# Window attention: relative logits shifted by predicated copies, the sum of the exponentials begun on GpSimd

## The chip, the cores and the metric

The kernel runs on one core of a Trainium2 chip. The metric is the device time of one execution in microseconds (us), as the median of several runs. The core's engines run side by side and meet through semaphores: TensorE (PE, with PEld for its weight loads), VectorE (DVE), ScalarE (ACT), GpSimd (POOL) and SyncE (SP), which issues the DMAs.

## What is computed

The input `x` has the shape 2 x 128 x 256 x 256. Two layers follow each other, each on the group-normalised input and added back to it. The first is attention in windows of 8 x 8 queries with 12 x 12 keys, four heads of 32 channels; the second a 3 x 3 convolution of 128 to 128 channels. The change is in the first, whose core is:

```python
attn = jnp.einsum('bnd,bmd->bnm', q * SCALE, k)
attn = attn + rel_pos_emb(q, rel_height, rel_width) + FIXED_MASK
attn = jax.nn.softmax(attn, axis=-1)
out = jnp.einsum('bnm,bmd->bnd', attn, v)
```

The fixed mask leaves a query only the keys of the same parity in both axes, so each window falls into four independent problems of 4 x 4 queries and 6 x 6 keys. `rel_pos_emb` multiplies each query by nine relative vectors for each axis (4 + 6 - 1) and then reads, for the query at position y, the six products that begin at 3 - y. That shift by 0 to 3 places is what the change works on; the sum of the softmax is the other.

## The kernel before

Three phases follow each other. The first loads and normalises the weights and takes the moments of the first image. The second is the attention, the third the convolution (untouched by the change).

The attention works through 128 units (strips of 8 rows by half a width), each of 16 windows in four groups of four windows, 512 groups in all. One group has eight pairs of a score tile: 128 partitions (two of the four parities, four heads, 16 queries) by eight pairs of 36 keys, 288 elements a partition (`NS = PAIRS * KN`). Beside each pair's 36 scores in PSUM stand the 2 x 9 products with the relative vectors (`KR = 54`), made by the same matmul (L595).

Every engine runs a loop `body(u, s, slot, on)` over the units and in it over the four groups g, with `n = 4u + g`; the order inside is written out by hand, and each engine works strictly in that order. The parts of one body belong to different groups: `on(n - 1, GT)` guards the part that works on the group before, `on(n - 2, GT)` that on the one before that. Semaphores count the groups done: `sem["max_done"] >= n` means that the maxima of groups 0 to n - 1 are there.

The steps of a group that the change touches, in the order of the data:

- PE L595: scores and relative products into `ps_s[g % 2]`. It waits for L699 of two groups before, which reads the same bank (`s2_done`).
- DVE L677: copies the 18 products of each pair to `rel`.
- POOL L884, twice: multiplies six runs of four neighbouring products by the 0/1 table `shift`, into `prod` (192 elements an axis).
- DVE L668: adds each run of four, so the one product that the partition's shift picks out is left, into `brel` (96 elements).
- POOL L868: adds both axes' six values to 36 per pair, `erel`.
- DVE L699: scores plus `erel` into `scores`; DVE L705: the maximum of each pair.
- POOL L891: subtracts the maximum. ACT L796: the exponential.
- DVE L672: the sum of each pair's 36 exponentials, `ssum`; DVE L683: its reciprocal.
- POOL L875: multiplies by the reciprocal into `d`, which PE transposes (L548) and multiplies with the values (L622).

Between these, DVE adds the projected output to the input (L692), spreads the queries over the heads (L726) and takes statistics (L718, L733, L742); POOL prepares the low halves of the next units' input (L900, L902); ACT evicts PSUM and normalises rows. In DVE's body stand L668, L672, L677, L683, L692, L699, L705, then L718, L726, L733 and L742; in POOL's L868, L875, L884 twice, L891, L900, L902.

Of the kernel before, what the change touches and what calls it, by code (L numbers as in the profile page):

```python
# [5 lines left out]
F32 = mybir.dt.float32  # L6
F16 = mybir.dt.float16
U32 = mybir.dt.uint32
ALU = mybir.AluOpType
# [17 lines left out]
RN = QS + KS - 1  # L27
# [59 lines left out]
def conv_preact_program(nc, x_in, wqkv_in, wout_in, rel_in, wconv_in, bias_in, ident_in, gsum_in,  # L87
                        shift_in, edge_in, own_head_in, x1_dram, out):
    with ExitStack() as ctx:
# [9 lines left out]
        gsum = sb("gsum", 128, F32)  # L99
        shift = sb("shift", 2 * QS, F32)  # L100
        own_head = sb("own_head", HEADS, F32)
# [175 lines left out]
        with ExitStack() as pa:  # L277
# [16 lines left out]
            with nc.Block() as block:  # L294
                @block.sync
                def _(sp):
                    sp.dma_start(raw[:, 0:3 * C], wqkv_in).then_inc(w_loaded, 16)
                    sp.dma_start(raw[:, 3 * C:3 * C + 2 * RN], rel_in).then_inc(w_loaded, 16)
                    sp.dma_start(raw[:, SPANS[1][0]:SPANS[1][1]], wout_in).then_inc(w_loaded, 16)
                    sp.dma_start(raw[:, SPANS[2][0]:SPANS[2][1]], wconv_in).then_inc(w_loaded, 16)  # L300
                    sp.dma_start(bias[:], bias_in).then_inc(w_loaded, 16)
                    sp.dma_start(ident[:], ident_in).then_inc(w_loaded, 16)
                    sp.dma_start(gsum[:], gsum_in).then_inc(w_loaded, 16)
                    sp.dma_start(shift[:], shift_in).then_inc(w_loaded, 16)
# [84 lines left out]
        with ExitStack() as pb:  # L389
            names = ("zf_done", "zh_done", "zl_done", "q_mm", "k_mm", "kf_done", "qb_done", "s_mm", "rel_out", "prod_done",  # L390
                     "b_done", "e_done", "s2_done", "max_done", "sub_done", "exp_done", "sum_done", "rcp_done",
# [14 lines left out]
            NS = PAIRS * KN  # L406
            rel = sb("rel", 2 * PAIRS * 2 * RN, F32, pb)
            prod = sb("prod", 2 * PAIRS * KS * QS, F32, pb)
            brel = sb("brel", 2 * PAIRS * KS, F32, pb)
# [3 lines left out]
            ssum = sb("ssum", 2 * PAIRS, F32, pb)  # L413
            srcp = sb("srcp", 2 * PAIRS, F32, pb)
            pt = sb("pt", 2 * 1024, F32, pb)
# [227 lines left out]
            def _(dve):  # L643
# [10 lines left out]
                link = [linker(dve, gn_sem[b]["step_done"]) for b in range(B)]  # L654

                def body(u, s, slot, on):
                    h = slot % 2
                    for g in range(GROUPS):
# [5 lines left out]
                        by_pair = lambda t, b: view(t, 0, 128, b * NS, [[KN, PAIRS], [1, KN]])  # L664
                        if on(n - 1, GT):

                            dve.wait_ge(sem["prod_done"], n)
                            dve.tensor_reduce(brel[:], view(prod, 0, 128, 0, [[QS, 2 * PAIRS * KS], [1, QS]]),  # L668
                                              AX.X, ALU.add).then_inc(sem["b_done"], 1)
                        if on(n - 2, GT):  # L670
                            dve.wait_ge(sem["exp_done"], n - 1)
                            dve.tensor_reduce(ssum[:, n8], by_pair(sp_, b0), AX.X, ALU.add  # L672
                                              ).then_inc(sem["sum_done"], 1)
                        if on(n, GT):
                            dve.wait_ge(sem["s_mm"], n + 1)
                            need(dve, sem["prod_done"], n - 1)
                            dve.tensor_copy(view(rel, 0, 128, b0 * PAIRS * 2 * RN, [[2 * RN, PAIRS], [1, 2 * RN]]),  # L677
                                            view(ps_s[g % 2], 0, 128, KN, [[KR, PAIRS], [1, 2 * RN]])
                                            ).then_inc(sem["rel_out"], 1)
                        if on(n - 2, GT):  # L680
                            dve.wait_ge(sem["sum_done"], n - 1)
                            need(dve, sem["norm_done"], n - 3)
                            dve.reciprocal(srcp[:, n8], ssum[:, n8]).then_inc(sem["rcp_done"], 1)  # L683
                        if on(u - 2 if g else u - 3, UNITS):

                            xu, xp, xh = (u - 2, g - 1, h) if g else (u - 3, PAR - 1, 1 - h)
                            if xp == 0:
# [170 lines left out]
            def _(pool):  # L858
                def body(u, s, slot, on):
                    h = slot % 2  # L860
                    for g in range(GROUPS):
                        n = u * GROUPS + g
                        b0, b1 = g % 2, 1 - g % 2
                        if on(n - 1, GT):

                            pool.wait_ge(sem["b_done"], n)
                            need(pool, sem["s2_done"], n - 1)
                            pool.tensor_tensor(view(erel, 0, 128, 0, [[KN, PAIRS], [KS, KS], [1, KS]]),  # L868
                                               view(brel, 0, 128, 0, [[KS, PAIRS], [0, KS], [1, KS]]),
                                               view(brel, 0, 128, PAIRS * KS, [[KS, PAIRS], [1, KS], [0, KS]]),  # L870
                                               ALU.add).then_inc(sem["e_done"], 1)
                        if on(n - 2, GT):
                            pool.wait_ge(sem["rcp_done"], n - 1)
# [4 lines left out]
                                               ).then_inc(sem["norm_done"], 1)  # L878
                        if on(n, GT):
                            pool.wait_ge(sem["rel_out"], n + 1)  # L880
                            need(pool, sem["b_done"], n)
                            for ax in range(2):

                                last = pool.tensor_tensor(  # L884
                                    view(prod, 0, 128, ax * PAIRS * KS * QS, [[KS * QS, PAIRS], [QS, KS], [1, QS]]),
                                    view(rel, 0, 128, b0 * PAIRS * 2 * RN + ax * RN, [[2 * RN, PAIRS], [1, KS], [1, QS]]),
                                    view(shift, 0, 128, ax * QS, [[0, PAIRS], [0, KS], [1, QS]]), ALU.mult)
                            last.then_inc(sem["prod_done"], 1)
                        if on(n - 1, GT):
                            pool.wait_ge(sem["max_done"], n)  # L890
                            pool.tensor_tensor(view(sp_, 0, 128, b1 * NS, [[KN, PAIRS], [1, KN]]),  # L891
                                               view(sp_, 0, 128, b1 * NS, [[KN, PAIRS], [1, KN]]),
                                               view(smax, 0, 128, b1 * PAIRS, [[1, PAIRS], [0, KN]]),
                                               ALU.subtract).then_inc(sem["sub_done"], 1)
                        v, p, vslot = (u + 2, g - 1, slot + 2) if g else (u + 1, PAR - 1, slot + 1)
# [268 lines left out]
```

## Time and profile before

| what | value |
|---|---|
| median of 3 runs | 3522.76 us (3522.46 to 3523.82) |
| the profiled execution | 3521.84 us |
| its span, first to last instruction | 3520.1 us |
| granted TensorE clock, mean | 0.991 |
| busy: PE, DVE, ACT, POOL | 93%, 94%, 80%, 75% |
| DMA | 431.58 MB, mean 123 GB/s |

The profile is of one execution, and its own time stands beside the median of the runs. A busy share is the time in which an engine had an instruction at work, over the whole span. It says nothing of which wait ends last in a stage; that is read from the rows in order of time. The start of a row is in us from the span's start, and idle time ahead of an instruction stands in square brackets with what ended it.

### The profile page before, as it was taken

The page shows a single profiled execution, that of the slowest core. Times are in us where ns is not written, and L with a number is a line of the kernel's source. Part 1 is how long each engine was busy: PE and PEld are TensorE (multiplying, and loading weights), DVE is VectorE, ACT ScalarE, POOL GpSimd, SP SyncE. Part 2 cuts the span into 40 slices and gives each one's busy share as a digit, 9 for nine tenths or more (in the row PEclk, how much of TensorE's full clock was granted, in tenths as well). Part 3 has the DMA queues.
Part 4 walks back from the last instruction along what each step waited for, and adds up shares of the span by engine and source line. Part 5 has one row for each costly group of instructions (what it writes and reads, how often), then busy time and mean ns, then how long its engine had stood idle before and what let it go on. Part 6 is the DMA issues. An engine that isn't in the chain of part 4 may idle for free. (4 is left out here: it accounts for less than half of the span.)

```text
span 3520.1 us, 135736 instructions
## 1 busy us (share of the span) xinstructions
PE 3280.4 (93%) x55822; PEld 2222.0 (63%) x55822; DVE 3314.1 (94%) x5655; ACT 2810.3 (80%) x4951; POOL 2643.7 (75%) x3839
## 2 busy tenths in 40 slices
PE   0699999999999999899999999999699999999999
PEld 0477777777777777677777777777244444444444
DVE  9799999999999999999999999999799888888887
ACT  0788888888888889799999999998667777777774
POOL 1688888888888878788888888888556665656664
PEclk9999999999999999999999999999799999999999
DMA  9334433443344333233333333332433443434332
GB/s 401 105 108 120 123 117 108 120 123 117 107 121 123 111 87 93 75 93 93 93 93 93 93 93 93 93 92 71 161 135 147 154 156 148 150 150 158 150 147 86
DMA packets 433702, 431.58 MB, mean 123 GB/s; under 512 B 10176, under 2 KB 406336, under 8 KB 414656
## 3 DMA queue, kind: packets, MB, share of 16 engines
q1 hardware_dynamic: 433088, 422.91, 37.3%
q8 instruction: 444, 7.27, 0.9%
q14 instruction: 170, 1.39, 0.1%
HBM read 288.39 MB, written 134.48 MB: 120 GB/s over the span
## 5 line engine op out<-in xcount | busy, mean ns | idle before, releaser
L1117 POOL TENSOR_TENSOR sb_tf<-sb_cf 128x1024 f32<-128x1024 f32 x256 | 610.1, 2384 | 416.0 <-DVE sb_tl L1098 386.7
L595 PEld LDWEIGHTS ps_s<-sb_kf,sb_qb 128*64 128x64 f32 x16384 | 523.5, 138 | 186.0 <-issue 111.0
L726 DVE TENSOR_TENSOR sb_qb<-ps_q,sb_own_head 128x1024 f32<-128x1024 f32 x512 | 621.0, 1213 | 10.5 <-PE ps_q L532 10.1
L1003 PE MATMUL ps_c<-sb_th,sb_wc_h 128*128 128x512 f16 x1536 | 586.2, 382 | 23.6 <-DVE sb_tl L1098 23.6
L595 PE MATMUL ps_s<-sb_kf,sb_qb 128*64 128x54 f32 x16384 | 592.0, 225 | 14.2 <-issue 9.0
L868 POOL TENSOR_TENSOR sb_erel<-sb_brel 128x288 f32<-128x288 f32 x512 | 351.3, 686 | 315.3 <-DVE sb_brel L668 272.9
L1003 PE MATMUL ps_c<-sb_th,sb_wc_l 128*128 128x512 f16 x1536 | 585.3, 381 | 0.0
L1003 PE MATMUL ps_c<-sb_tl,sb_wc_h 128*128 128x512 f16 x1536 | 585.1, 381 | 0.0
L884 POOL TENSOR_TENSOR sb_prod<-sb_rel,sb_shift 128x192 f32<-128x192 f32 x1024 | 502.8, 512 | 1.4 <-DVE sb_rel L677 1.4
L1032 ACT CAST sb_th<-sb_tf 128x1024 f16<-128x1024 f32 x256 | 263.9, 1043 | 274.5 <-POOL sb_tf L1117 273.4
L1098 DVE TENSOR_TENSOR sb_tl<-sb_tf,sb_th 128x1024 f16<-128x1024 f32 x256 | 424.6, 1659 | 17.1 <-ACT sb_th L1032 17.1
L605 PE MATMUL ps_v<-sb_wq_h,sb_zz 128*64 128x128 f16 (+1 forms) x8192 | 434.0, 220 | 1.9 <-issue 1.7
L902 POOL TENSOR_TENSOR sb_zz<-sb_zf,sb_zz 128x264 f16<-128x264 f32 (+1 forms) x512 | 376.3, 735 | 78.6 <-ACT sb_zz L851 78.6
L1088 DVE SCALAR_TENSOR_TENSOR sb_oc<-ps_c,sb_wscale,sb_oc 128x1024 f32<-128x1024 f32 x256 | 322.5, 1280 | 80.7 <-PE ps_c L1003 80.4
L796 ACT ACTIVATE sb_scores<-sb_scores,sb_alpha 128x288 f32<-128x288 f32 x512 | 274.4, 536 | 154.4 <-POOL sb_scores L891 143.9
L764 ACT COPY sb_kf<-ps_k 128x576 f32<-128x576 f32 x512 | 331.0, 646 | 72.2 <-PE ps_k L537 71.5
L637 PE MATMUL ps_y<-sb_of,sb_wo 128*128 128x256 f32 x1024 | 335.7, 410 | 45.9 <-DVE sb_x L692 33.7
L605 PE MATMUL ps_v<-sb_wq_l,sb_zz 128*64 128x128 f16 (+1 forms) x4096 | 376.0, 220 | 0.3 <-issue 0.3
L605 PEld LDWEIGHTS ps_v<-sb_wq_h,sb_zz 128*64 128x64 f16 (+1 forms) x8192 | 372.5, 110 | 5.0 <-issue 4.5
L1024 ACT ACTIVATE sb_cf<-sb_xc,sb_dtab,sb_ctab 128x32 f32<-128x32 f32 (+2 forms) x768 | 357.3, 552 | 17.8 <-DMA sb_xc<-x 17.8
L622 PE MATMUL ps_o<-sb_pt,sb_vf 124*32 124x64 f32 x16384 | 336.6, 222 | 24.9 <-ACT sb_pt L792 24.5
L875 POOL TENSOR_TENSOR sb_d<-sb_scores,sb_srcp 128x288 f32<-128x288 f32 x512 | 342.5, 669 | 10.3 <-DVE sb_srcp L683 6.9
(131 smaller groups left out, 7564.4 us busy)
## 6 DMA issues: line engine op xcount, KB each, us to landing
sb_xc<-x SPq DMA_DIRECT2D x64, 1280.0 KB, 5.4
sb_x<-rows SPq DMA_DIRECT2D x128, 512.0 KB, 4.0
x<-sb_x SPq DMA_DIRECT2D x128, 512.0 KB, 3.8
out<-sb_oc SPq DMA_DIRECT2D x64, 1024.0 KB, 3.9
sb_xb<-rows SPq DMA_DIRECT2D x124, 520.0 KB, 5.9
sb_abuf<-rows SPq DMA_DIRECT2D x16, 2048.0 KB, 12.3
sb_st<-rows SPq DMA_DIRECT2D x64, 512.0 KB, 5.1
sb_xb<-rows SPq DMA_DIRECT2D x4, 780.0 KB, 11.0
```

The costliest lines, as they stand in the source:

```text
L595: last = pe.matmul(s_at, qb[:, qc:qc + QB], kf[:, kc:kc + KR], start=True, stop=True)
L605: last = pe.matmul(ps_v[hi * HK:hi * HK + keys, p * C:(p + 1) * C], z_at(z, vslot, p, GW * WK * vg + hi * HSTEP, [[1, keys]]), w[:, 2 * C: ...
L622: last = pe.matmul(o_at, v_at, p_at, start=True, stop=True)
L726: dve.tensor_tensor(view(qb, 0, 128, vh * QBW + p * NW * QB, [[QB, NW], [QN, HEADS], [1, QN]]), view(ps_q, 0, 128, 0, [[QN, NW], [0, HEADS ...
L868: pool.tensor_tensor(view(erel, 0, 128, 0, [[KN, PAIRS], [KS, KS], [1, KS]]), view(brel, 0, 128, 0, [[KS, PAIRS], [0, KS], [1, KS]]), view ...
L875: pool.tensor_tensor(view(d, 0, 128, b0 * DB, [[HK, 4], [DLO, 2], [1, KN]]), view(sp_, 0, 128, b0 * NS, [[KN, PAIRS], [1, KN]]), view(srcp ...
L884: last = pool.tensor_tensor(view(prod, 0, 128, ax * PAIRS * KS * QS, [[KS * QS, PAIRS], [QS, KS], [1, QS]]), view(rel, 0, 128, b0 * PAIRS ...
L902: pool.tensor_tensor(z_at(zl, vslot, p, first, dims), view(zf, 0, 128, (vslot % 2) * PAR * PLANE + p * PLANE + first, dims), z_at(zh, vslo ...
L1003: last = pe.matmul(m_at, wt[:, tap], t_at(z), start=(c == 0), stop=(c == 8))
L1024: last = act.activation(view(cf, 0, 128, c0 + off, dims), view(xc, 0, 128, r + off, dims), ACT.Identity, bias=dtab[:, col], scale=ctab[:, ...
L1098: dve.tensor_tensor(view(tl, 0, 128, at, [[CW, PAIRROWS], [1, W]]), view(tf, 0, 128, k * TF, [[W, PAIRROWS], [1, W]]), view(th, 0, 128, at ...
L1117: pool.tensor_tensor(tf[:, k * TF:(k + 1) * TF], view(cf, 0, 128, c0 + ra * W, [[2 * W, PAIRROWS], [1, W]]), view(cf, 0, 128, c0 + rb * W, ...
```

## The change

Three things are changed, all in the attention.

The shift is done by the bits of its amount. `turn` holds, for each partition and axis, whether the shift has a two in it and whether it has a one. L678 copies, where the first bit is set, the products two places further on over the first seven, in PSUM in place (8 pairs x 2 axes x 7). L683 copies the first six of each to `brel` (96 elements). L702 copies over them, where the second bit is set, those one place further on. `rel`, `prod`, the two multiplications on GpSimd and the reduction L668 are gone, and `brel` has two buffers.

The sum of the exponentials is made in three steps. L879 on GpSimd adds the upper 18 of each pair's 36 to the lower 18 (`half_sums`, 144 elements), L895 on GpSimd 9 to 9 (`quarter_sums`, 72 elements), and L686 on VectorE reduces the nine.

On GpSimd the subtraction of the maximum now stands ahead of the normalisation; L887 is what was L868, L901 was L891, L908 was L875, L917 and L919 were L900 and L902. On VectorE L696 was L692, L707 was L683, L711 was L699, L717 was L705, L738 was L726, L745 was L733, L754 was L742.

```diff
@@ VectorE, in body
-                        if on(n - 1, GT):
-                            dve.wait_ge(sem["prod_done"], n)
-                            dve.tensor_reduce(brel[:], view(prod, 0, 128, 0, [[QS, 2 * PAIRS * KS], [1, QS]]),
-                                              AX.X, ALU.add).then_inc(sem["b_done"], 1)
-                        if on(n - 2, GT):
-                            dve.wait_ge(sem["exp_done"], n - 1)
-                            dve.tensor_reduce(ssum[:, n8], by_pair(sp_, b0), AX.X, ALU.add
-                                              ).then_inc(sem["sum_done"], 1)
                         if on(n, GT):
                             dve.wait_ge(sem["s_mm"], n + 1)
-                            need(dve, sem["prod_done"], n - 1)
-                            dve.tensor_copy(view(rel, 0, 128, b0 * PAIRS * 2 * RN, [[2 * RN, PAIRS], [1, 2 * RN]]),
-                                            view(ps_s[g % 2], 0, 128, KN, [[KR, PAIRS], [1, 2 * RN]])
-                                            ).then_inc(sem["rel_out"], 1)
+                            dve.copy_predicated(rel_at(g, 0, KS + 1), turned_by(0, KS + 1), rel_at(g, 2, KS + 1)
+                                                ).then_inc(sem["by_two"], 1)
+                        if on(n, GT):
+                            dve.wait_ge(sem["by_two"], n + 1)
+                            need(dve, sem["e_done"], n - 1)
+                            dve.tensor_copy(brel_at(b0), rel_at(g, 0, KS)).then_inc(sem["rel_out"], 1)
                         if on(n - 2, GT):
-                            dve.wait_ge(sem["sum_done"], n - 1)
-                            need(dve, sem["norm_done"], n - 3)
-                            dve.reciprocal(srcp[:, n8], ssum[:, n8]).then_inc(sem["rcp_done"], 1)
+                            dve.wait_ge(sem["quarter"], n - 1)
+                            dve.tensor_reduce(ssum[:, n8], view(quarter_sums, 0, 128, 0, [[KN // 4, PAIRS], [1, KN // 4]]),
+                                              AX.X, ALU.add).then_inc(sem["sum_done"], 1)
...
+                        if on(n, GT):
+                            dve.wait_ge(sem["rel_out"], n + 1)
+                            dve.copy_predicated(brel_at(b0), turned_by(1, KS), rel_at(g, 1, KS)
+                                                ).then_inc(sem["b_done"], 1)
+                        if on(n - 2, GT):
+                            dve.wait_ge(sem["sum_done"], n - 1)
+                            need(dve, sem["norm_done"], n - 3)
+                            dve.reciprocal(srcp[:, n8], ssum[:, n8]).then_inc(sem["rcp_done"], 1)
@@ GpSimd, in body
+                        if on(n - 2, GT):
+                            pool.wait_ge(sem["exp_done"], n - 1)
+                            need(pool, sem["quarter"], n - 2)
+                            pool.tensor_tensor(view(half_sums, 0, 128, 0, [[KN // 2, PAIRS], [1, KN // 2]]),
+                                               view(sp_, 0, 128, b0 * NS, [[KN, PAIRS], [1, KN // 2]]),
+                                               view(sp_, 0, 128, b0 * NS + KN // 2, [[KN, PAIRS], [1, KN // 2]]), ALU.add
+                                               ).then_inc(sem["half"], 1)
...
+                        if on(n - 2, GT):
+                            pool.wait_ge(sem["half"], n - 1)
+                            need(pool, sem["sum_done"], n - 2)
+                            pool.tensor_tensor(view(quarter_sums, 0, 128, 0, [[KN // 4, PAIRS], [1, KN // 4]]),
+                                               view(half_sums, 0, 128, 0, [[KN // 2, PAIRS], [1, KN // 4]]),
+                                               view(half_sums, 0, 128, KN // 4, [[KN // 2, PAIRS], [1, KN // 4]]), ALU.add
+                                               ).then_inc(sem["quarter"], 1)
+                        if on(n - 1, GT):
+                            pool.wait_ge(sem["max_done"], n)
+                            pool.tensor_tensor(view(sp_, 0, 128, b1 * NS, [[KN, PAIRS], [1, KN]]),
+                                               view(sp_, 0, 128, b1 * NS, [[KN, PAIRS], [1, KN]]),
+                                               view(smax, 0, 128, b1 * PAIRS, [[1, PAIRS], [0, KN]]),
+                                               ALU.subtract).then_inc(sem["sub_done"], 1)
                         if on(n - 2, GT):
                             pool.wait_ge(sem["rcp_done"], n - 1)
...
-                        if on(n, GT):
-                            pool.wait_ge(sem["rel_out"], n + 1)
-                            need(pool, sem["b_done"], n)
-                            for ax in range(2):
...
-                            last.then_inc(sem["prod_done"], 1)
-                        if on(n - 1, GT):
-                            pool.wait_ge(sem["max_done"], n)
```

On GpSimd, in the attention's steady state, one body in the kernel before reads (line, operation, written tile, read tiles, partitions x elements):

```order
L868 TENSOR_TENSOR sb_erel<-sb_brel 128x288
L875 TENSOR_TENSOR sb_d<-sb_scores,sb_srcp 128x4x2x36
L884 TENSOR_TENSOR sb_prod<-sb_rel,sb_shift 128x192 x2
L891 TENSOR_TENSOR sb_scores<-sb_scores,sb_smax 128x288
L900 COPY sb_zz<-sb_zz 128x2x66x2
L902 TENSOR_TENSOR sb_zz<-sb_zf,sb_zz 128x66x4
```

and in the changed kernel:

```order
L879 TENSOR_TENSOR sb_half_sums<-sb_scores 128x144
L887 TENSOR_TENSOR sb_erel<-sb_brel 128x288
L895 TENSOR_TENSOR sb_quarter_sums<-sb_half_sums 128x72
L901 TENSOR_TENSOR sb_scores<-sb_scores,sb_smax 128x288
L908 TENSOR_TENSOR sb_d<-sb_scores,sb_srcp 128x4x2x36
L917 COPY sb_zz<-sb_zz 128x2x66x2
L919 TENSOR_TENSOR sb_zz<-sb_zf,sb_zz 128x66x4
```

The two additions for group n - 2 stand ahead of the subtraction for group n - 1, and the subtraction has moved ahead of the normalisation.

On VectorE one body in the kernel before reads:

```order
L668 TENSOR_REDUCE sb_brel<-sb_prod 128x96
L672 TENSOR_REDUCE sb_ssum<-sb_scores 128x8
L677 COPY sb_rel<-ps_s 128x144
L683 RECIPROCAL sb_srcp<-sb_ssum 128x8
L692 SCALAR_TENSOR_TENSOR sb_x<-ps_y,sb_oscale,sb_x 128x4x64
L699 TENSOR_TENSOR sb_scores<-ps_s,sb_erel 128x288
L705 TENSOR_REDUCE sb_smax<-sb_scores 128x8
L718 BN_STATS sb_stats<-sb_x 128x6 x2
L726 TENSOR_TENSOR sb_qb<-ps_q,sb_own_head 128x1024
```

and in the changed kernel:

```order
L678 COPY_PREDICATED ps_s<-sb_turn,ps_s 128x8x2x7
L683 COPY sb_brel<-ps_s 128x96
L686 TENSOR_REDUCE sb_ssum<-sb_quarter_sums 128x8
L696 SCALAR_TENSOR_TENSOR sb_x<-ps_y,sb_oscale,sb_x 128x4x64
L702 COPY_PREDICATED sb_brel<-sb_turn,ps_s 128x96
L707 RECIPROCAL sb_srcp<-sb_ssum 128x8
L711 TENSOR_TENSOR sb_scores<-ps_s,sb_erel 128x288
L717 TENSOR_REDUCE sb_smax<-sb_scores 128x8
L738 TENSOR_TENSOR sb_qb<-ps_q,sb_own_head 128x1024
```

The sum (L686) stands ahead of the scores (L711) and the maximum (L717) of the next group, and now waits for GpSimd's L895 instead of ScalarE's exponential.

## Rows read from the trace of the kernel before

**Rows 1.** The page, busy us (share of the span) and instructions of each engine.

```profile
PE 3280.4 (93%) x55822; PEld 2222.0 (63%) x55822; DVE 3314.1 (94%) x5655; ACT 2810.3 (80%) x4951; POOL 2643.7 (75%) x3839
```

**Rows 2.** Busy time by stretch: start:end, length, engines' us, PEclk, DMA share, GB/s.

```profile
100.00:140.00 40.00, 23.00 (x372) 15.07 (x376) 26.41 (x52) 28.22 (x45) 22.61 (x36) 1.00 0.41 131
2470.00:2500.00 30.00, 5.95 (x12) 2.39 (x13) 12.52 (x14) 11.13 (x23) 8.06 (x4) 0.50 0.52 201
300.00:2300.00 2000.00, 1932.95 (x43618) 1507.89 (x43617) 1971.38 (x4094) 1766.26 (x3284) 1723.20 (x3048) 1.00 0.37 103
```

**Rows 3.** Groups by line, 300 to 2300 us, DVE: count, busy us, mean ns, idle before.

```profile
L699 DVE TENSOR_TENSOR sb_scores<-ps_s,sb_erel 128x288 f32<-128x288 f32 x437 | 195.7, 448 | 0.0
```

**Rows 4.** In order of time, DVE, 2004.78 to 2009.52 us: start, duration, line.

```profile
2004.78 0.54 DVE L668 TENSOR_REDUCE sb_brel<-sb_prod 128x96 f32<-128x384 f32 x1
2005.24 0.44 DVE L672 TENSOR_REDUCE sb_ssum<-sb_scores 128x8 f32<-128x288 f32 x1
2005.60 0.30 DVE L677 COPY sb_rel<-ps_s 128x144 f32<-128x144 f32 x1
2005.81 0.19 DVE L683 RECIPROCAL sb_srcp<-sb_ssum 128x8 f32<-128x8 f32 x1
2005.92 0.43 DVE L692 SCALAR_TENSOR_TENSOR sb_x<-ps_y,sb_oscale,sb_x 128x256 f32<-128x256 f32 x1
2006.28 0.44 DVE L699 TENSOR_TENSOR sb_scores<-ps_s,sb_erel 128x288 f32<-128x288 f32 x1
2006.75 0.45 DVE L705 TENSOR_REDUCE sb_smax<-sb_scores 128x8 f32<-128x288 f32 x1
2007.25 1.22 DVE L726 TENSOR_TENSOR sb_qb<-ps_q,sb_own_head 128x1024 f32<-128x1024 f32 x1
2008.39 1.21 DVE L733 TENSOR_REDUCE sb_tmax<-sb_x 128x4 f32<-128x1024 f32 x1
2009.52 0.54 DVE L668 TENSOR_REDUCE sb_brel<-sb_prod 128x96 f32<-128x384 f32 x1
```

**Rows 5.** In order of time, POOL, 2000.88 to 2005.40 us.

```profile
2000.88 0.68 POOL L868 TENSOR_TENSOR sb_erel<-sb_brel 128x288 f32<-128x288 f32 x1
2001.53 0.67 POOL L875 TENSOR_TENSOR sb_d<-sb_scores,sb_srcp 128x288 f32<-128x288 f32 x1
2002.15 0.98 POOL L884 TENSOR_TENSOR sb_prod<-sb_rel,sb_shift 128x192 f32<-128x192 f32 x2
2003.09 0.67 POOL L891 TENSOR_TENSOR sb_scores<-sb_scores,sb_smax 128x288 f32<-128x288 f32 x1
2003.70 0.41 POOL L900 COPY sb_zz<-sb_zz 128x264 f16<-128x264 f16 x1
2004.07 0.73 POOL L902 TENSOR_TENSOR sb_zz<-sb_zf,sb_zz 128x264 f16<-128x264 f32 x1
2005.40 0.69 POOL L868 TENSOR_TENSOR sb_erel<-sb_brel 128x288 f32<-128x288 f32 x1 [0.60 <-DVE sb_brel L668]
```

**Rows 6.** Groups by line, POOL, whole span: busy us, mean ns, idle before.

```profile
L1117 POOL TENSOR_TENSOR sb_tf<-sb_cf 128x1024 f32<-128x1024 f32 x256 | 610.1, 2384 | 416.0 <-DVE sb_tl L1098 386.7 <-ACT sb_cf L1024 29.2
L884 POOL TENSOR_TENSOR sb_prod<-sb_rel,sb_shift 128x192 f32<-128x192 f32 x1024 | 502.8, 512 | 1.4 <-DVE sb_rel L677 1.4
...
L380 POOL TENSOR_TENSOR sb_gw<-sb_gw,sb_half_k 128x384 f32<-128x384 f32 x1 | 1.0, 992 | 0.1
...
L1129 POOL MEMSET const-float32-0.0<- 128x1 f32 x1 | 0.1, 98 | 0.2 <-issue 0.2
```

**Rows 7.** In order of time, 118 to 132 us, the attention's first groups: POOL, DVE, ACT.

```profile
123.58 0.68 POOL L868 TENSOR_TENSOR sb_erel<-sb_brel 128x288 f32<-128x288 f32 x1
124.30 0.46 DVE L699 TENSOR_TENSOR sb_scores<-ps_s,sb_erel 128x288 f32<-128x288 f32 x1 [0.58 <-POOL sb_erel L868]
...
129.54 0.67 POOL L891 TENSOR_TENSOR sb_scores<-sb_scores,sb_smax 128x288 f32<-128x288 f32 x1
130.25 0.54 ACT L796 ACTIVATE sb_scores<-sb_scores,sb_alpha 128x288 f32<-128x288 f32 x1 [1.98 <-POOL sb_scores L891]
```

More of the change, by code:

```diff
@@ L87, in conv_preact_program @@
 def conv_preact_program(nc, x_in, wqkv_in, wout_in, rel_in, wconv_in, bias_in, ident_in, gsum_in,
-                        shift_in, edge_in, own_head_in, x1_dram, out):
+                        turn_in, edge_in, own_head_in, x1_dram, out):
     with ExitStack() as ctx:
@@ L99, in conv_preact_program @@
         gsum = sb("gsum", 128, F32)
-        shift = sb("shift", 2 * QS, F32)
+        turn = sb("turn", 4, U32)
         own_head = sb("own_head", HEADS, F32)
@@ L303, in _ @@
                     sp.dma_start(gsum[:], gsum_in).then_inc(w_loaded, 16)
-                    sp.dma_start(shift[:], shift_in).then_inc(w_loaded, 16)
+                    sp.dma_start(turn[:], turn_in).then_inc(w_loaded, 16)
                     sp.dma_start(edge[:], edge_in).then_inc(w_loaded, 16)
@@ L389, in conv_preact_program @@
         with ExitStack() as pb:
-            names = ("zf_done", "zh_done", "zl_done", "q_mm", "k_mm", "kf_done", "qb_done", "s_mm", "rel_out", "prod_done",
+            names = ("zf_done", "zh_done", "zl_done", "q_mm", "k_mm", "kf_done", "qb_done", "s_mm", "rel_out", "by_two", "half", "quarter",
                      "b_done", "e_done", "s2_done", "max_done", "sub_done", "exp_done", "sum_done", "rcp_done",
@@ L406, in conv_preact_program @@
             NS = PAIRS * KN
-            rel = sb("rel", 2 * PAIRS * 2 * RN, F32, pb)
-            prod = sb("prod", 2 * PAIRS * KS * QS, F32, pb)
-            brel = sb("brel", 2 * PAIRS * KS, F32, pb)
+            brel = sb("brel", 2 * 2 * PAIRS * KS, F32, pb)
             erel = sb("erel", NS, F32, pb)
@@ L413, in conv_preact_program @@
             ssum = sb("ssum", 2 * PAIRS, F32, pb)
+            half_sums, quarter_sums = sb("half_sums", NS // 2, F32, pb), sb("quarter_sums", NS // 4, F32, pb)
             srcp = sb("srcp", 2 * PAIRS, F32, pb)
@@ L654, in _, with rel_at, turned_by, brel_at @@
                 link = [linker(dve, gn_sem[b]["step_done"]) for b in range(B)]
+                def rel_at(g, step, cols):
+                    return view(ps_s[g % 2], 0, 128, KN + step, [[KR, PAIRS], [RN, 2], [1, cols]])
+                def turned_by(bit, cols):
+                    return view(turn, 0, 128, 2 * bit, [[0, PAIRS], [1, 2], [0, cols]])
+                def brel_at(b):
+                    return view(brel, 0, 128, b * 2 * PAIRS * KS, [[2 * KS, PAIRS], [KS, 2], [1, KS]])
                 def body(u, s, slot, on):
@@ L868, in body @@
                             pool.tensor_tensor(view(erel, 0, 128, 0, [[KN, PAIRS], [KS, KS], [1, KS]]),
-                                               view(brel, 0, 128, 0, [[KS, PAIRS], [0, KS], [1, KS]]),
-                                               view(brel, 0, 128, PAIRS * KS, [[KS, PAIRS], [1, KS], [0, KS]]),
+                                               view(brel, 0, 128, b1 * 2 * PAIRS * KS, [[2 * KS, PAIRS], [0, KS], [1, KS]]),
+                                               view(brel, 0, 128, b1 * 2 * PAIRS * KS + KS,
+                                                    [[2 * KS, PAIRS], [1, KS], [0, KS]]),
                                                ALU.add).then_inc(sem["e_done"], 1)
+                        if on(n - 2, GT):
[11 more added lines that the diff above has]
+                                               ALU.subtract).then_inc(sem["sub_done"], 1)
                         if on(n - 2, GT):
@@ L878, in body @@
                                                ).then_inc(sem["norm_done"], 1)
-                        if on(n, GT):
-                            pool.wait_ge(sem["rel_out"], n + 1)
-                            need(pool, sem["b_done"], n)
-                            for ax in range(2):
[L884 to L887, printed above, removed]
-                            last.then_inc(sem["prod_done"], 1)
-                        if on(n - 1, GT):
-                            pool.wait_ge(sem["max_done"], n)
[L891 to L894, printed above, removed]
                         v, p, vslot = (u + 2, g - 1, slot + 2) if g else (u + 1, PAR - 1, slot + 1)
@@ L1139 @@
     groups = (part[:, None] // GROUP == part[None, :] // GROUP).astype(np.float32)
-    shift = np.concatenate([(QS - 1 - part[:, None] % QS == np.arange(QS)),
-                            (QS - 1 - (part[:, None] // QS) % QS == np.arange(QS))], axis=1).astype(np.float32)
+    steps = np.stack([QS - 1 - part % QS, QS - 1 - part // QS % QS], axis=1)
+    turn = np.concatenate([steps // 2, steps % 2], axis=1).astype(np.uint32)
     first = np.tile((np.arange(STRIPS) % (STRIPS // B) != 0), (128, 1))
@@ L1153 @@
         "groups": groups,
-        "shift": shift,
+        "turn": turn,
         "edge": np.concatenate([first, final], axis=1).astype(np.float32),
```

## The prediction

> **What bounds the kernel now.** I read the page's busy times first [rows 1]: over the span VectorE (DVE) is busy 94%, TensorE (PE) 93%, GpSimd (POOL) 75%, so an average names no bound. The change lies in the attention phase alone, so the next view is busy time by stretch [rows 2]: from 300 to 2300 us VectorE works 1971.4 of 2000 us and GpSimd 1723.2. The grouped rows of that stretch give the pace: L699 runs once per group, 437 times [rows 3], so a group of four windows takes 2000 / 437 = 4.577 us, and the phase has 512 of them, about 2343 us.
>
> Then VectorE in order of time [rows 4]. What counts is the distance from one start to the next, not the duration: a following instruction whose input is ready starts some 0.08 us before its predecessor's end (2005.60 to 2005.81 us for a copy of 0.30 us). Only L705, which waits for L699 just ahead of it, starts after its predecessor's end (0.47 us for 0.44). From one L668 to the next are 4.74 us, with no idle time: VectorE sets the pace. GpSimd, in its own rows [rows 5], works without a gap from L868 to L902 and then waits 0.60 us for L668. PE's row shows no shortage of work either, but its busy time is modelled, and it is not asked for more here.
>
> **The loop that the change closes.** The order printed from both kernels shows what durations can't. Call a turn of either engine's loop body a body; both bodies of one turn work on the same group number n.
>
> GpSimd, body n: half sums (n-2), L887 erel (n-1), quarter sums (n-2), L901 subtraction of the maximum (n-1), L908 normalisation (n-2), L917 and L919. VectorE, body n: the two steps of the shift (n), L686 sum (n-2), which waits for the quarter sums, L696, the second predicated copy, reciprocal, L711 scores, L717 maximum (n-1), then the longer tail (L738, statistics). GpSimd's L901 waits for L717. Both engines run in order, so one circle leads from the quarter sums of body n through VectorE's L686 to L717, to L901, L908, L917, L919, half sums, L887, and to the quarter sums of body n+1. It advances **one group per round**: its length is a floor for the group, however busy either engine is. Before, nothing like it was there. VectorE's first waits (L668, L672) were for products made earlier in GpSimd's previous body, ahead of the subtraction, and for exponentials from ScalarE. The longest circle between the two was L705, L891, L900, L902, L868, L699: 0.61 + 0.37 + 0.69 + 0.68 on GpSimd, 0.47 + 0.45 on VectorE, with hand-overs 3.4 us, hidden under 4.577.
>
> **The new circle, part by part**, start to start except at hand-overs.
> - VectorE: L686 reduces 72 elements. From 288 elements (0.44 us) to 1024 (1.21) a reduction grows 1.05 ns an element [rows 4], so 0.21 us, less the 0.08 overlap 0.13. L696 is the old L692: 0.36. The predicated copy of 96 elements has no row; nearest is L677, a copy of 144 from the same PSUM tile, 0.30: 0.25, start to start 0.16. Ends: the reciprocal's 0.11, and 0.26 if each element took two cycles. Reciprocal 0.11, scores to maximum 0.47, maximum to its end 0.45. Sum 1.68 us.
> - GpSimd [rows 5]: L901 0.61, L908 0.62, copy 0.37, L919 0.69 (0.73 less the 0.04 by which the copy, 0.41, overlaps it), L887 0.65, all unchanged instructions. The additions are priced from [rows 6]. One column costs 98 ns; L380 with 384 columns of two full operands 992, so (992 - 98) / 384 = 2.33 ns a column. The half sums (144) come to 0.43 us, start to start 0.39; the quarter sums (72) to 0.27, all of it, as VectorE waits for the end. Low end: L884's 512 ns for 192 taken in proportion, 0.38 (0.34) and 0.19. High end: the line through L380 and L1117, 2.175 ns a column and 157 ns fixed, 0.47 (0.43) and 0.31. Sum at my values 3.60 us.
> - Hand-overs: L868 ends at 124.26, L699 starts at 124.30 [rows 7]: 0.04 from GpSimd to VectorE. L668 ends at 2005.32, L868 starts at 2005.40 [rows 4, 5]: 0.08 the other way.
>
> The round is 1.68 + 3.60 + 0.12 = **5.40 us**, 0.82 over the present group. At the low ends it is 5.22, at the high ends 5.59.
>
> What the GpSimd additions cost is the least certain term. The Trainium skill ("GPSIMD Engine Reference", Elementwise — side-by-side cycle accounting) speaks against this move: it gives about 2.6 cycles an element for a two-input operation on GpSimd against 1 on VectorE, about 156 ns of dispatch for VectorE, and keeps elementwise work on VectorE. An estimate from those figures (2.17 ns an element at the page's 1.2 GHz, the dispatch taken for GpSimd too) makes the additions 0.47 and 0.31 us, the round 5.48 and the kernel about 3980 us. The trace agrees with it at L380 (989 ns by the estimate, 992 measured) and not at L884 (573 and 512).
>
> **What is off the path, and what covers it.** VectorE loses L668, L672 and L677: 0.46 + 0.36 + 0.21 = 1.03 us a group. It gains L686 (0.13), the first predicated copy of 112 elements (0.26 + 0.03, since the next instruction waits for it), the copy of 96 (0.16) and the second predicated copy (0.16): 0.74. It saves 0.29 us, but from VectorE's share of time, which no longer decides. From L717's end its tail is 1.14 + 1.13 us (L738 and L745), then 0.45 for the first predicated copy and the copy: 2.72 us, while the circle's GpSimd half needs 3.60 and two hand-overs. So it will wait 1.0 us a group at L686, about 2 in groups without statistics. That slack also covers the first predicated copy, whose price is bounded like the second's. GpSimd loses 0.94 us (both products) and gains 0.65 in additions; this too is only share.
>
> The half sums wait for the exponentials as well. L891 ends at 130.21 and L796 runs from 130.25 for 0.54 [rows 7]: with the hand-over, 1.29 us after L901 starts, while GpSimd reaches the half sums after 0.61 + 0.62 + 0.37 + 0.69 = 2.29. Hidden by 1.0 us; if ScalarE came later than that, the round would grow by the rest. PE is released by L711 and has a longer round to work in. Its normalised input (L908) comes later in GpSimd's body than before, within 2 us of L711's end, before its transposes, which follow the scores, values and outputs in its body. SP has one small load of another constant.
>
> **Sum.** 512 x (5.40 - 4.577) = +421 us. In the last seven groups GpSimd has no L917 and L919 left (their unit lies past the end), 1.06 us less each: -7. The profiled execution took 3521.84 us, so 3936; the median of the runs is 0.9 us above it: **3937 us**, some 11.8% longer. The ends of the round give 3844 (5.22) and 4034 (5.59).
>
> **Rivals.**
> - *VectorE stays the bound.* If GpSimd's half of the circle fitted under VectorE's tail of 2.72 us, the saved 0.29 us would show: 512 x 0.29 = 148, 3375 us, faster. For it speaks that VectorE has no idle time today. Against it: 3.60 + 0.12 would have to shrink by 1 us, when the five unchanged instructions alone take 2.94 with both additions free. 3 in 100.
> - *Predicated copies far dearer.* At 1.2 us each, as much as a 1024-element reduction, the second would put 1.04 us on the circle: round 6.44, +953, about 4470 us. No row of such an instruction is there to exclude it. 3 in 100.
> - *TensorE's clock falls.* The granted clock was 0.50 (1.2 GHz) from 2470 to 2500 us, with PE at work 20% of the time after the attention phase had ended, and 1.00 (2.4 GHz) from 100 to 140 us with 57% [rows 2]. PE's work is 1932.95 / 437 = 4.42 us a group; at half clock, at most 8.84, and the kernel at most 5704 us, at a midpoint of 7.1 us 4814. The Trainium skill ("TensorE: Matmul & The Clock Gate", The HAM clock gate) says that idleness brings the throttle back. Here PE would still work 82% of a round, more than in the stretch that kept 2.4 GHz. 2 in 100.
> - *The loss is only what the saving gives back.* A round near 4.58 us would come out within 0.2%; that needs the same shrinkage, 0.8 us, as the first rival. 1 in 100.
>
> **Numbers.** The circle as priced has 91 in 100. Its bounds, 3844 to 4034, make the range, 3840 to 4040: some one in ten of its chance, for unread waits, and the rivals stay outside. This kernel's runs can tell about 0.2% (7 us) from no change. Faster 0.03, same 0.01, slower 0.96.
>
> **What would show it.** L686 should be VectorE's one large idle time, 1 to 2 us before each, released by the quarter sums (L895). GpSimd should wait only before L901, for L717, by VectorE's 1.68 us and hand-overs. Group pace 5.4 us; L879 0.43, L895 0.27, L702 0.25 us. The prediction is wrong if VectorE stays without gaps, or if GpSimd waits for exponentials (L879) instead.

## The result and the profile after

| | before | changed |
|---|---|---|
| median | 3524.15 us (6 runs, 3522.46 to 3525.14) | 4000.76 us (6 runs, 3999.35 to 4002.05) |
| the profiled execution | 3521.84 us | 3999.35 us |
| ratio to before | 1 | 1.1353, 95% interval 1.1338 to 1.1367 |

The kernel is 13.5% slower. The forecast was 3937 us in a range of 3840 to 4040: the sign and the mechanism came out, the size by 64 us too small. Held against [rows 1], every engine that the attention uses has a smaller busy share in the changed kernel:

```profile
PE 3343.1 (84%) x55822; PEld 2212.5 (55%) x55822; DVE 3198.4 (80%) x6167; ACT 2826.6 (71%) x4951; POOL 2504.2 (63%) x3839
```

VectorE has 116 us less to do than before and GpSimd 140 us less, and still the kernel lost 477. Nor did the instructions that stayed become slower: in the mean L738 takes 1213 ns, as L726 did, L887 688 ns (L868 686) and L901 671 ns (L891 670); L696 is 42 ns longer than L692 was, but L711 is shorter than L699 by as much. So the time is not in work but in waiting. Who waited for whom from 300 to 2300 us (total, times, longest):

```profile
POOL sb_scores L901 <- DVE sb_smax L717: 669.3, 361, 4.7
DVE sb_ssum L686 <- POOL sb_quarter_sums L895: 405.1, 354, 2.2
ACT sb_scores L808 <- POOL sb_scores L901: 401.3, 350, 3.9
PEld ps_y L636 <- DVE sb_x L696: 363.3, 263, 4.1
```

The first two rows are the circle: GpSimd waits for VectorE's maximum, and VectorE for GpSimd's quarter sums, in all but a few of the groups. The other two rows follow from the slower pace: neither VectorE nor GpSimd waits for ScalarE or TensorE in turn (GpSimd 1.8 us in all for exponentials, VectorE 0.4 for TensorE). One round of it, GpSimd in order of time (start, duration, line), to be held against [rows 5]:

```profile
2004.96 0.67 POOL L901 TENSOR_TENSOR sb_scores<-sb_scores,sb_smax 128x288 f32<-128x288 f32 x1 [1.81 <-DVE sb_smax L717]
2005.59 0.67 POOL L908 TENSOR_TENSOR sb_d<-sb_scores,sb_srcp 128x288 f32<-128x288 f32 x1
2006.21 0.42 POOL L917 COPY sb_zz<-sb_zz 128x264 f16<-128x264 f16 x1
2006.59 0.73 POOL L919 TENSOR_TENSOR sb_zz<-sb_zf,sb_zz 128x264 f16<-128x264 f32 x1
2007.28 0.44 POOL L879 TENSOR_TENSOR sb_half_sums<-sb_scores 128x144 f32<-128x144 f32 x1
2007.68 0.68 POOL L887 TENSOR_TENSOR sb_erel<-sb_brel 128x288 f32<-128x288 f32 x1
2008.32 0.32 POOL L895 TENSOR_TENSOR sb_quarter_sums<-sb_half_sums 128x72 f32<-128x72 f32 x1
2010.46 0.67 POOL L901 TENSOR_TENSOR sb_scores<-sb_scores,sb_smax 128x288 f32<-128x288 f32 x1 [1.82 <-DVE sb_smax L717]
```

and VectorE over the same time, against [rows 4]:

```profile
2007.06 0.27 DVE L678 COPY_PREDICATED ps_s<-sb_turn,ps_s 128x112 f32<-128x112 uint32 x1
2007.36 0.26 DVE L683 COPY sb_brel<-ps_s 128x96 f32<-128x96 f32 x1
2008.67 0.23 DVE L686 TENSOR_REDUCE sb_ssum<-sb_quarter_sums 128x8 f32<-128x72 f32 x1 [1.05 <-POOL sb_quarter_sums L895]
2008.82 0.48 DVE L696 SCALAR_TENSOR_TENSOR sb_x<-ps_y,sb_oscale,sb_x 128x256 f32<-128x256 f32 x1
2009.21 0.26 DVE L702 COPY_PREDICATED sb_brel<-sb_turn,ps_s 128x96 f32<-128x96 uint32 x1
2009.37 0.20 DVE L707 RECIPROCAL sb_srcp<-sb_ssum 128x8 f32<-128x8 f32 x1
2009.49 0.41 DVE L711 TENSOR_TENSOR sb_scores<-ps_s,sb_erel 128x288 f32<-128x288 f32 x1
2009.93 0.45 DVE L717 TENSOR_REDUCE sb_smax<-sb_scores 128x8 f32<-128x288 f32 x1
```

Read the two lists as one. L895 ends at 2008.64, VectorE's sum starts at 2008.67; the maximum ends at 2010.38, GpSimd's subtraction starts at 2010.46, and from one subtraction to the next are 5.50 us. In that round each engine stands still while the other works: GpSimd 1.82 us, VectorE 1.05. Over the stretch L686 ran 362 times in 2000 us, 5.52 us a group against 4.577 [rows 3].

### The profile page after: what moved, and what is told of

The parts are those of the page before. It is cut to its first block and busy times, and to the rows that moved or that the text cites. A ratio compares the mean times of both kernels' runs of the same rounds, so it can differ in the third digit from the quotient of the medians.

```text
span 3997.6 us, 136759 instructions
## 1 busy us (share of the span) xinstructions
PE 3343.1 (84%) x55822; PEld 2212.5 (55%) x55822; DVE 3198.4 (80%) x6167; ACT 2826.6 (71%) x4951; POOL 2504.2 (63%) x3839
## 5 line engine op out<-in xcount | busy, mean ns | idle before, releaser
L901 POOL TENSOR_TENSOR sb_scores<-sb_scores,sb_smax 128x288 f32<-128x288 f32 x512 | 343.6, 671 | 940.7 <-DVE sb_smax L717 940.7
L636 PE MATMUL ps_y<-sb_of,sb_wo 128*128 128x256 f32 x1024 | 355.4, 429 | 491.4 <-DVE sb_x L696 488.9
L738 DVE TENSOR_TENSOR sb_qb<-ps_q,sb_own_head 128x1024 f32<-128x1024 f32 x512 | 621.0, 1213 | 10.2 <-PE ps_q L531 10.1
L686 DVE TENSOR_REDUCE sb_ssum<-sb_quarter_sums 128x8 f32<-128x72 f32 x512 | 116.5, 228 | 597.5 <-POOL sb_quarter_sums L895 597.4
L636 PEld LDWEIGHTS ps_y<-sb_of,sb_wo 128*128 128x128 f32 x1024 | 153.4, 189 | 686.8 <-DVE sb_x L696 510.6
L919 POOL TENSOR_TENSOR sb_zz<-sb_zf,sb_zz 128x264 f16<-128x264 f32 (+1 forms) x512 | 378.2, 739 | 80.6 <-ACT sb_zz L863 80.6
L887 POOL TENSOR_TENSOR sb_erel<-sb_brel 128x288 f32<-128x288 f32 x512 | 352.0, 688 | 0.0
```

The source lines that it names most:

```text
L636: pe.matmul(ps_y[:, 0:QP], wo[:], of[:, ob * 1024 + g * QP:ob * 1024 + (g + 1) * QP], start=True, stop=True).then_inc(sem["y_mm"], 1)
L738: dve.tensor_tensor(view(qb, 0, 128, vh * QBW + p * NW * QB, [[QB, NW], [QN, HEADS], [1, QN]]), view(ps_q, 0, 128, 0, [[QN, NW], [0, HEADS ...
L919: pool.tensor_tensor(z_at(zl, vslot, p, first, dims), view(zf, 0, 128, (vslot % 2) * PAR * PLANE + p * PLANE + first, dims), z_at(zh, vslo ...
```

## The experiments

The theory is the circle: one group per round, and a round is the sum of all that stands on it, whoever is idle. The rival is that the added instructions cost what they cost, wherever they stand. In the diffs below, a name such as sub(n - 1) stands for the whole block of that step for that group: half and quarter for the two additions, erel for L887, sub for L901, norm for L908, prod for the products L884, shift for the predicated copies and the copy, x1 for L696, preparation for L917 and L919. Times below are medians; "before" was run beside each, at 3524.1 to 3524.6 us.

**The order on GpSimd: the normalisation ahead of the subtraction.** The blocks of L901 and L908 change places.

```diff
-    sub(n - 1)    # waits for max_done
     norm(n - 2)   # waits for rcp_done
+    sub(n - 1)
```

> The changed kernel with GpSimd's normalisation put back ahead of the subtraction, nothing else. Theory: the normalisation needs only the reciprocal, runs while VectorE works towards the maximum and leaves the circle, which shortens by its 0.62 us, from 5.50 to 4.88: 4001 - 512 x 0.62 = 3683 us, 3660 to 3720. Rival (instructions cost, order does not): 4000 us.

Measured: 3690.76 us, ratio 1.0470 (1.0453 to 1.0488). Same instructions, 310 us less than the changed kernel, where 512 x 0.62 = 317 was expected. GpSimd's rows show the normalisation (here L902) in the time in which GpSimd had stood idle for the maximum:

```profile
2005.17 0.67 POOL L902 TENSOR_TENSOR sb_d<-sb_scores,sb_srcp 128x288 f32<-128x288 f32 x1 [1.00 <-DVE sb_srcp L707]
2005.99 0.67 POOL L908 TENSOR_TENSOR sb_scores<-sb_scores,sb_smax 128x288 f32<-128x288 f32 x1
```

The rival falls with this run: the order of these two blocks alone was two thirds of the loss.

**The order on GpSimd: erel behind the quarter sums.** The blocks of L887 and L895 change places.

```diff
     half(n - 2)
-    erel(n - 1)
     quarter(n - 2)
+    erel(n - 1)
```

> The changed kernel with GpSimd's quarter sums directly behind the half sums, ahead of erel, nothing else. Theory: erel (0.64 us) leaves the circle, since the scores need it only 0.8 us after the sum begins; the quarter sums now wait for the half sums just ahead of them, some 0.1. Round 5.50 - 0.55: 4001 - 512 x 0.55 = 3720 us, 3690 to 3750. Rival (it is the amount of work on GpSimd): 4000 us.

Measured: 3742.88 us, ratio 1.0618 (1.0599 to 1.0638): 258 us or 0.50 us a group less than the changed kernel. L887's 0.64 us left the circle, and part of it came back, as the quarter sums then wait for the half sums just ahead of them (31.4 us of idle time over 400 groups, 0.08 each, and the overlap of 0.04 is lost).

**One more addition on the circle.** Before the quarter sums, the same addition into a spare tile.

```diff
+    pool.tensor_tensor(spare, half_sums[0:9 of 18], half_sums[9:18 of 18], ALU.add)
     pool.tensor_tensor(quarter_sums, half_sums[0:9 of 18], half_sums[9:18 of 18], ALU.add)
```

> The changed kernel with one more addition of 72 columns on GpSimd, just ahead of the quarter sums, into a spare tile nobody reads. Theory: 0.33 us less the 0.04 of overlap lies wholly on the circle though GpSimd is idle a third of the time: 4001 + 512 x 0.29 = 4149 us, 4135 to 4165. Rival (GpSimd has idle time to take it): 4000 us.

Measured: 4138.49 us, ratio 1.1741 (1.1719 to 1.1762), 138 us more than the changed kernel, 0.27 us a group. GpSimd was idle a third of its time, and a 0.32 us instruction cost almost its whole start-to-start distance of 0.28:

```profile
2005.74 0.32 POOL L896 TENSOR_TENSOR sb_spare<-sb_half_sums 128x72 f32<-128x72 f32 x1
2006.02 0.32 POOL L899 TENSOR_TENSOR sb_quarter_sums<-sb_half_sums 128x72 f32<-128x72 f32 x1
```

**One more reduction off the circle.** In VectorE's tail, behind L738.

```diff
+    dve.tensor_reduce(spare[:], view(zrow, 0, 128, 0, [[32, 8], [1, 32]]), AX.X, ALU.add)
```

> The changed kernel with one more reduction of 256 columns on VectorE in the tail behind L738 (0.41 us, 0.33 start to start), into a spare tile nobody reads. Theory: covered by VectorE's wait of 1.0 us or more for the quarter sums: no change, 3995 to 4010 us. Rival (VectorE's work still sets the pace): 4001 + 512 x 0.33 = 4170 us.

Measured: 4006.69 us, ratio 1.1367 (1.1346 to 1.1388), which overlaps the changed kernel's 1.1338 to 1.1367. The reduction takes 409 ns and was paid from VectorE's wait:

```profile
DVE sb_ssum L687 <- POOL sb_quarter_sums L898: 288.8, 352, 1.9
```

The wait shrank from 405.1 to 288.8 us, which over 361 groups is 0.32 us each. So 0.32 us on one engine costs almost nothing, and 0.28 us on the other costs 138.

**The shift alone.** No half and quarter sums; VectorE sums 288 exponentials, in L686's place.

```diff
-    half(n - 2), quarter(n - 2)
...
-    dve.wait_ge(sem["quarter"], n - 1)
-    dve.tensor_reduce(ssum[:, n8], view(quarter_sums, 0, 128, 0, [[KN // 4, PAIRS], [1, KN // 4]]),
+    dve.wait_ge(sem["exp_done"], n - 1)
+    dve.tensor_reduce(ssum[:, n8], by_pair(sp_, b0), AX.X, ALU.add
```

> The shift by predicated copies alone: no half and quarter sums, VectorE sums 288 exponentials as before the change, all other order as in the change. Theory: no circle through the quarter sums; VectorE bound again, 0.46 + 0.21 removed and 0.30 + 0.16 + 0.16 added: 4.52 us a group, about 3495 us, 3470 to 3525. Rival (the predicated copies are part of the loss): 3600 us or more.

Measured: 3523.59 us, ratio 0.9999 (0.9990 to 1.0009). The predicated copies are no part of the loss, as expected; but the gain of some 30 us did not come. VectorE loses L668 and L677, 0.67 us a group, and gains two predicated copies and a copy, 0.30 + 0.17 + 0.16 start to start: 0.63 and not 0.62. The 0.04 left is a gain only where VectorE's tail has statistics: 216 groups ran from 300 to 1300 us, before 215. From 1300 us on one group in four has none, and in it VectorE now waits for GpSimd's erel (25.0 of 25.5 us, in 55 waits in all): 220 groups ran from 1300 to 2300 us, before 222.

**The sums alone.** The kernel before, with half sums ahead of its L868 and quarter sums behind it, and VectorE's sum reading nine quarter sums.

```diff
+    half(n - 2)
     erel(n - 1)
+    quarter(n - 2)
     norm(n - 2)
     prod(n), twice
     sub(n - 1)
```

> The sums alone: the kernel before with its shift by products, and with half and quarter sums on GpSimd at the change's places and the small sum on VectorE in the place of the old one; GpSimd's order otherwise as before (normalisation, products, subtraction). Theory: from the end of the quarter sums VectorE's sum to reciprocal 0.75 with hand-overs, then normalisation 0.62, products 0.94, subtraction 0.62, preparation 0.38 + 0.69, half sums 0.40, erel 0.64, quarter sums 0.33: 5.37 us a group, about 3930 us, 3880 to 3970, so nearly the whole loss although VectorE loses 0.22 us of work. Rival (the shift's part closes the loop): near 3520 us.

Measured: 4041.09 us, ratio 1.1469 (1.1450 to 1.1488). The whole loss is here, though VectorE has less work than before; the time lies 71 us beyond the expected range. The waits show what that missed:

```profile
DVE sb_ssum L673 <- POOL sb_quarter_sums L883: 414.1, 356, 1.9
POOL sb_d L890 <- DVE sb_srcp L684: 238.6, 356, 1.0
POOL sb_erel L876 <- DVE sb_brel L669: 103.7, 320, 4.2
```

The last row is the term left out: erel, which stands ahead of the quarter sums, also waits for the reduction of the products, and that stands behind VectorE's whole tail: 103.7 us over 356 groups, 0.29 each. With the predicated copies erel's input is ready a body earlier, which fits the 40 us by which the change as a whole beats the sums alone; it was not tried by itself.

**The circle cut on VectorE.** The sum and the reciprocal move from ahead of the scores to behind the maximum; nothing else changes.

```diff
-    sum(n - 2)
     x1(n), second predicated copy(n)
-    reciprocal(n - 2)
     scores(n - 1), maximum(n - 1)
+    sum(n - 2), reciprocal(n - 2)
```

> The changed kernel with VectorE's sum and reciprocal moved behind the maximum, nothing else; every instruction of the change is still there. Theory (one circle through quarter sums, sum, scores, maximum, subtraction, normalisation, preparation, half sums, erel): the circle is cut, since the maximum no longer stands behind the sum. What is left is maximum, L901, L908, L917, L919, half sums, erel, scores: 0.63 + 0.62 + 0.38 + 0.69 + 0.40 + 0.69 + 0.03 + 0.44 + 0.45 + 0.08 = 4.41 us, and VectorE's own 4.44: about 3450 us, 3425 to 3490, faster than before. Rival (the added instructions are what costs, wherever they stand): near 4000 us.

Measured: 3510.91 us, ratio 0.9963 (0.9948 to 0.9977): 490 us less than the changed kernel by moving two instructions. The circle was the whole loss; but the gain over before is 13 us and not 35 to 100, so the time lies 21 us beyond the expected range. VectorE from the end of a group without statistics through the next, which has them, and GpSimd's subtraction at both ends of the first:

```profile
2006.09 0.46 DVE L703 TENSOR_TENSOR sb_scores<-ps_s,sb_erel 128x288 f32<-128x288 f32 x1 [1.00 <-POOL sb_erel L887]
2006.59 0.45 DVE L709 TENSOR_REDUCE sb_smax<-sb_scores 128x8 f32<-128x288 f32 x1
2006.95 0.22 DVE L713 TENSOR_REDUCE sb_ssum<-sb_quarter_sums 128x8 f32<-128x72 f32 x1
2007.21 0.20 DVE L718 RECIPROCAL sb_srcp<-sb_ssum 128x8 f32<-128x8 f32 x1
...
2011.12 0.45 DVE L709 TENSOR_REDUCE sb_smax<-sb_scores 128x8 f32<-128x288 f32 x1
...
2002.66 0.67 POOL L901 TENSOR_TENSOR sb_scores<-sb_scores,sb_smax 128x288 f32<-128x288 f32 x1 [0.80 <-DVE sb_smax L709]
2007.12 0.67 POOL L901 TENSOR_TENSOR sb_scores<-sb_scores,sb_smax 128x288 f32<-128x288 f32 x1 [0.78 <-DVE sb_smax L709]
```

From maximum to maximum are 4.53 us with statistics, not 4.44: the reciprocal now waits for the sum just ahead of it (0.26 us start to start, where a free sum had 0.15). In the group without statistics a second circle is the bound, from the maximum through the subtraction and on to erel and the scores: VectorE waits 1.00 us for erel (59 such waits, 53.1 of their 56.9 us from 1300 us on), and the round from subtraction to subtraction is 4.46. So what is gained from 300 to 1300 us (220 groups, before 215) is in part lost again from 1300 to 2300 (219, before 222).

**All instructions kept, both orders rewritten.**

```diff
 GpSimd
-    half(n - 2), erel(n - 1), quarter(n - 2), sub(n - 1), norm(n - 2), preparation
+    sub(n - 1), norm(n - 2), erel(n), half(n - 1), quarter(n - 1), preparation
 VectorE
-    shift(n), sum(n - 2), x1, shift(n), reciprocal(n - 2), scores(n - 1), maximum(n - 1)
+    shift(n), x1, shift(n), scores(n - 1), sum(n - 2), maximum(n - 1), reciprocal(n - 2)
```

> All of the change's instructions in another order. GpSimd: subtraction (n-1), normalisation (n-2), erel (n), half and quarter sums (n-1), then the preparation. VectorE: scores, sum, maximum, reciprocal, so that no instruction waits for the one just ahead of it. Theory: the circles are short, quarter sums to sum, maximum, subtraction, normalisation, erel, half sums, quarter sums about 3.3 us and erel to scores to maximum to subtraction 2.9. Then VectorE is left with 4.40 us in groups with statistics; TensorE from one group's scores to the next without a wait was 4.37 in the run with the sum behind the maximum. About 4.40 a group: 3524 - 512 x 0.18 = 3430 us, 3410 to 3480, faster than both. Rival (with the circle gone the added instructions still take back the gain): 3510 or more, as with the sum behind the maximum.

Measured: 3415.72 us, ratio 0.9687 (0.9673 to 0.9700): 585 us less than the changed kernel and 3.1% less than before. The stretch from 300 to 1300 us, in which the statistics of the second image are taken too, and that from 1300 to 2300 (columns as in [rows 2]):

```profile
300.00:1300.00 1000.00, 981.62 (x22842) 795.23 (x22841) 972.65 (x2409) 932.71 (x1725) 850.74 (x1592) 1.00 0.40 120
1300.00:2300.00 1000.00, 982.36 (x22905) 795.61 (x22903) 928.35 (x2331) 931.90 (x1723) 850.45 (x1605) 1.00 0.33 94
```

The counts are nearly the same in both, though VectorE has less to do in the second: 458 groups in 2000 us, 4.37 us each. TensorE, at work 98% of the time, is now nearest to a bound, and its longest wait in total has no releaser. The longest of all is GpSimd's for ScalarE's exponentials, 1.8 us in the changed kernel:

```profile
POOL sb_half_sums L901 <- ACT sb_scores L808: 199.6, 250, 3.0
PEld ps_s L594 <- issue: 156.1, 460, 1.2
```

The expectation's time held; its reason, that VectorE would be left with 4.40 us, did not: VectorE still waits 42.3 us for the quarter sums and 32.7 for TensorE. That TensorE alone sets this pace was not tested: ScalarE is 93% busy, and the quarter sums that VectorE waits for stand behind its exponentials.

**The same order without the additions.** VectorE sums 288 exponentials; half and quarter sums are left out of GpSimd.

```diff
-    half(n - 1), quarter(n - 1)
...
-    dve.wait_ge(sem["quarter"], n - 1)
+    dve.wait_ge(sem["exp_done"], n - 1)
```

> The reordered kernel (scores, sum, maximum, reciprocal on VectorE; subtraction, normalisation, erel, preparation on GpSimd) without the half and quarter sums: VectorE sums 288 exponentials itself. Theory: with the circle out of the way the additions are worth what VectorE saves by them, 0.36 - 0.15 = 0.21 us a group, in the groups with statistics, where VectorE's work then is some 4.61 us against 4.40: between 3480 and 3540 us, against 3416 with them. Rival (the gain of the reordered kernel is from the order alone, the additions add nothing): 3400 to 3430 us.

Measured: 3448.91 us, ratio 0.9787 (0.9771 to 0.9804). The time lies between the expected range and the rival's, and neither held. The additions are worth 33 us once the order lets them, less than expected, since VectorE's groups with statistics took 4.44 to 4.50 us without them (from one L683 to the next) where 4.61 had been assumed, and with them the pace stops at 4.37. Most of the reordered kernel's gain, 75 of 109 us, is there without them. This kernel and the one with the shift alone (3523.59 us) have the same instructions, so these 75 us are the order's. With it went VectorE's idle time ahead of the maximum (15.1 us from 300 to 2300 us with the shift alone), which had stood right behind the scores that it waits for, and ahead of the scores (25.5 us, for erel); here neither shows any.

## Why the prediction was right

**The circle.** As forecast, VectorE's one large wait is at L686, released by L895 (405.1 us in 354 waits, 1.14 each; forecast 1 to 2), and GpSimd waits only at L901 for L717, 1.82 us a round (forecast 1.68 and hand-overs, 1.80). GpSimd waited 1.8 us in all for exponentials, so ScalarE stayed off the circle. Two reorderings and one addition moved the time by nearly what they took off the circle or put on it (310, 258 and 138 us, where 317, 282 and 148 were expected), and a third reordering, which cut it, took away the whole loss.

**The size.** The round was forecast at 5.40 us and is 5.50 in the rows shown, 5.52 in the mean: the step that was mis-sized. Term by term, measured against forecast: quarter sums 0.32 for 0.27, L696 0.39 for 0.36, sum 0.15 for 0.13, L901 0.63 for 0.61, half sums to erel 0.40 for 0.39, copy and reciprocal 0.01 each, L711 to L717 0.44 for 0.47, L887 0.64 for 0.65; hand-overs 0.03 and 0.08 for 0.04 and 0.08. That makes 0.10 us, and the mean round is 0.02 longer than the one shown. 0.12 us times 512 is the missing 61 of 64 us. The largest single miss is the quarter sums: with 450 ns for 144 columns and 326 for 72,

```profile
L879 POOL TENSOR_TENSOR sb_half_sums<-sb_scores 128x144 f32<-128x144 f32 x362 | 162.8, 450 | 1.8 <-ACT sb_scores L808 1.8
L917 POOL COPY sb_zz<-sb_zz 128x264 f16<-128x264 f16 x353 | 149.9, 425 | 0.0
L895 POOL TENSOR_TENSOR sb_quarter_sums<-sb_half_sums 128x72 f32<-128x72 f32 x362 | 117.9, 326 | 0.0
```

the line through these two sizes has 1.72 ns a column and a fixed 202 ns. The forecast took the fixed part from a one-column fill (98 ns) and so priced the smaller one too low. The estimate from the figures of the Trainium skill ("GPSIMD Engine Reference", Elementwise — side-by-side cycle accounting), 0.47 and 0.31 us and 3980 us, came nearer. That is in part luck: at these sizes its price for a column is too high (2.17 ns for 1.72) and its fixed part, VectorE's dispatch, too low (156 ns for 202).

One reading had no effect. The prediction says of [rows 4] that only L705 starts after its predecessor's end, and that the 4.74 us hold no idle time; but L726 too starts there 0.05 us after the end of L705. The same sequence took 4.60 us elsewhere (701.90 to 706.50 us before), and the sum rests on the mean, 4.577.

**What lies off the path.** The covered terms were covered: an extra reduction in VectorE's tail did not show. VectorE's saving was 0.25 us a group, not 0.29 (L683 0.17, L686 0.15, L678 0.30, L702 0.16 for 1.03). GpSimd's share fell as said.

**The rivals.** That VectorE stays the bound is ruled out by its 1.05 us of waiting, and a round near 4.58 us by the 5.52 measured. The predicated copies have a plain copy's price:

```profile
L678 DVE COPY_PREDICATED ps_s<-sb_turn,ps_s 128x112 f32<-128x112 uint32 x362 | 97.0, 268 | 0.1
L683 DVE COPY sb_brel<-ps_s 128x96 f32<-128x96 f32 x362 | 93.1, 257 | 12.4
L702 DVE COPY_PREDICATED sb_brel<-sb_turn,ps_s 128x96 f32<-128x96 uint32 x361 | 91.6, 254 | 0.0
```

TensorE's granted clock stayed at 0.99 from 300 to 2300 us, with PE busy 82% of the time, so that rival has no part in it.

**Occupancy.** The Trainium skill ("Perfetto Trace Analysis", Identifying the Most-Contended Engine) says to work first on the engine with the highest occupancy, TensorE aside. That was VectorE in [rows 1], the change took work off it, and the kernel lost 13.5%; with both orders rewritten, the additions that take work off it were worth 33 us. The busy shares named the engine that set the pace before; the circle could be read, ahead of the run, only from the two orders and their waits.

## What to carry to other kernels

Before work is moved from one engine to another, write down both engines' orders and follow every wait round. If a path leaves an instruction, goes through the other engine and comes back to the same instruction one turn later, the sum along it is a floor for the turn, and idle time on either engine doesn't shorten it. Such a path can be cut by order alone: put the instruction that waits for the other engine behind the one that the other engine waits for. Moving the sum and its reciprocal behind the maximum was worth 490 us here, and rewriting both orders 585, with the same instructions. Along a path an instruction is priced by start-to-start distance, and one that waits for its direct predecessor cost about 0.1 us more in these runs than with another between them (sum to reciprocal 0.26 us for 0.15).

## What the runs showed of the hardware that was not expected

- A predicated copy on VectorE costs what a plain copy costs: 254 ns for 96 elements (plain: 257), 268 ns for 112 in place in PSUM. The forecast had priced it so, without a row of one.
- A VectorE instruction was about 42 ns shorter right behind the reciprocal: L692 was 433 ns behind it before, and 475 as L696 behind the small sum; L699 was 448 ns behind L692 and 405 as L711 behind the reciprocal. The two cancel here. Both read PSUM, but L730, which reads SBUF, shows the same: with the reciprocal just ahead of the first of its two instructions their mean is 659 ns, otherwise 680. The cause was not tested.
- GpSimd's small additions took 326 ns for 72 columns and 450 ns for 144, so half the columns cost 72% of the time.
